# 84 kept table-group pairs in six spans; vectors in halves; sums, relus and x moved between engines

## The edit

- `SPANS` goes from seven spans to six: the first has two groups instead of one, and 84 (kept table, group) pairs are looked up by matmuls instead of 80. Units go from 640 to 672, those ahead of the dense work from 48 to 96; fetched pairs go from 168 to 166, indirect DMAs from 1344 to 1328.
- `SHARES` gives other shares of the units to the twelve stages; `SUMS_AT` caps how many sums VectorE makes at each stage, five of them at stage 6 (first top layer).
- The even and the odd tables' vectors go into two contiguous halves of `vec`, so that a placing writes neighbouring columns; the order of the top layer's weights follows on the host. The two halves of a placing are laid among the stage's units.
- The relus and the making of x move from VectorE to ScalarE.

```diff
-SPANS = ((1, 6), (2, 4), (3, 4), (3, 6), (3, 4), (2, 6), (2, 6))
+SPANS = ((2, 6), (3, 4), (3, 6), (3, 4), (3, 6), (2, 6))
-SHARES = (1, 1, 2, 2, 2, 2, 1, 1, 1, 1, 1, 1)
+SHARES = (3, 3, 9, 9, 9, 9, 2, 2, 2, 2, 2, 2)
+SUMS_AT = (1, 0, 1, 1, 1, 1, 5, 1, 0, 1, 1, 0)
-US_HEAD, US_PAIR, US_SPLIT, US_STEP, US_DENSE, US_MARGIN = 6.0, 10.1, 18.0, 6.4, 30.0, 14.0
+US_HEAD, US_PAIR, US_SPLIT, US_STEP, US_DENSE, US_MARGIN = 6.0, 10.1, 24.0, 6.4, 30.0, 14.0
...
-            landed_at_stage.append(min(max(landed, needed), len(fetches)))
+            before = landed_at_stage[-1] if landed_at_stage else int((at - US_HEAD - US_MARGIN) / US_PAIR)
+            landed_at_stage.append(min(max(min(landed, before + SUMS_AT[stage]), needed, before), len(fetches)))
...
             def place_low(g, n):
                 octet = octets[n]
-                at = slice(1 + 2 * octet[0], 1 + 2 * octet[-1] + 1, 2)
+                at = slice(1 + octet[0], 1 + octet[-1] + 1)
                 act.wait_ge(turned, 2 * g + n + 1)
-                for half in range(2):
-                    last = act.activation(vec[half * dim:(half + 1) * dim, :, at].rearrange("p b k -> p k b"),
-                                          work_ps[0:dim, 0:len(octet), half * dim:(half + 1) * dim], ACT.Copy)
-                last.then_inc(placed_low, 1)
+                for unit_range, halves in spread(g, n, (0, 1)):
+                    for half in halves:
+                        last = act.activation(vec[half * dim:(half + 1) * dim, :, at],
+                                              work_ps[0:dim, 0:len(octet), half * dim:(half + 1) * dim].rearrange("p k b -> p b k"),
+                                              ACT.Copy)
+                    if 1 in halves:
+                        last.then_inc(placed_low, 1)
+                    kept_units(unit_range.start, unit_range.stop)
...
+            def relu_top1(g):
+                act.wait_ge(top1_done, g + 1)
+                act.activation(th1[:, :, :], work_ps[:, 0:4, :], ACT.Relu).then_inc(top1_relu, 1)
...
+            def make_x(g):
+                act.wait_ge(bot3_done, g + 1)
+                act.activation(x_sb[0:dim, :], work_ps[0:dim, 6, :], ACT.Relu, bias=bb2_sb[:, 0:1])
+                for half in range(2):
+                    last = act.activation(vec[half * dim:(half + 1) * dim, :, 0],
+                                          work_ps[0:dim, 6, half * dim:(half + 1) * dim], ACT.Relu, bias=bb2_sb[:, 0:1])
+                last.then_inc(x_ready, 1)
...
             def place_high(g, n):
                 octet = octets[n]
-                at = slice(2 + 2 * octet[0], 2 + 2 * octet[-1] + 1, 2)
+                at = slice(1 + tables // 2 + octet[0], 1 + tables // 2 + octet[-1] + 1)
...
-                if n == "top1":
-                    dve.wait_ge(top1_done, g + 1)
-                    dve.tensor_scalar(th1[:, :, :], work_ps[:, 0:4, :], 0.0, None, ALU.max).then_inc(top1_relu, 1)
```

More of the change, by code:

```diff
@@ L115, in units_after_stage, with z_samples, spread @@
         return units_before[g * STAGES + stage + 1]
[L117 to L121, removed]
+    def z_samples(g, samples, other):
+        samples = samples if span_of[g] < len(spans) - 1 else samples[:2] or other[:2]
+        return [(r, q) for r in samples for q in range(4)]
+    def spread(g, stage, work):
+        begin, end = units_before[g * STAGES + stage], units_after_stage(g, stage)
         parts = max(1, end - begin)
         for n in range(parts):
-            yield range(begin + n, min(begin + n + 1, end)), copies[len(copies) * n // parts:len(copies) * (n + 1) // parts]
+            yield range(begin + n, min(begin + n + 1, end)), work[len(work) * n // parts:len(work) * (n + 1) // parts]
     landed_at_stage = []
@@ L413, in place_low @@
                 octet = octets[n]
-                at = slice(1 + 2 * octet[0], 1 + 2 * octet[-1] + 1, 2)
+                at = slice(1 + octet[0], 1 + octet[-1] + 1)
                 act.wait_ge(turned, 2 * g + n + 1)
-                for half in range(2):
-                    last = act.activation(vec[half * dim:(half + 1) * dim, :, at].rearrange("p b k -> p k b"),
-                                          work_ps[0:dim, 0:len(octet), half * dim:(half + 1) * dim], ACT.Copy)
-                last.then_inc(placed_low, 1)
+                for unit_range, halves in spread(g, n, (0, 1)):
[6 more added lines that the diff above has]
+                    kept_units(unit_range.start, unit_range.stop)
             def copy_z(g, turn):
-                for n, (unit_range, copies) in enumerate(z_shares(g, turn, ACT_SAMPLES, DVE_SAMPLES)):
+                for n, (unit_range, copies) in enumerate(spread(g, 2 + turn, z_samples(g, ACT_SAMPLES, DVE_SAMPLES))):
                     kept_units(unit_range.start, unit_range.stop)
@@ L428, in copy_z, with relu_top2, relu_bottom1, relu_bottom2 @@
                 last.then_inc(z_copied_act, 1)
+            def relu_top1(g):
+                act.wait_ge(top1_done, g + 1)
+                act.activation(th1[:, :, :], work_ps[:, 0:4, :], ACT.Relu).then_inc(top1_relu, 1)
+            def relu_top2(g):
+                act.wait_ge(top2_done, g + 1)
+                for m in range(kt2):
+                    last = act.activation(th2[:, m, :], work_ps[:, 4 + m, :], ACT.Relu, bias=tb1_sb[:, m:m + 1])
+                last.then_inc(top2_relu, 1)
+            def relu_bottom1(g):
+                act.wait_ge(bot1_done, g + 1)
+                act.activation(bh1[:, :, :], work_ps[:, 0:4, :], ACT.Relu).then_inc(bot1_relu, 1)
+            def relu_bottom2(g):
+                act.wait_ge(bot2_done, g + 1)
+                for m in range(kb2):
+                    last = act.activation(bh2[:, m, :], work_ps[:, 4 + m, :], ACT.Relu, bias=bb1_sb[:, m:m + 1])
+                last.then_inc(bot2_relu, 1)
+            def make_x(g):
[5 more added lines that the diff above has]
+                last.then_inc(x_ready, 1)
             def finish(g):
@@ L448, in _ @@
                     split_parts(k + 1, parts * r // units_per_half, parts * (r + 1) // units_per_half)
+            act.wait_ge(bot_loaded, 16 * 7)
+            relu_bottom1(0)
+            relu_bottom2(0)
+            make_x(0)
             act.wait_ge(top_loaded, 16 * 7)
@@ L451, in _ @@
                 place_low(g, 0)
-                after_stage(g, 0)
                 place_low(g, 1)
-                after_stage(g, 1)
                 for turn in range(turns):
                     copy_z(g, turn)
+                relu_top1(g)
                 after_stage(g, 6)
+                relu_top2(g)
                 after_stage(g, 7)
@@ L460, in _ @@
                 after_stage(g, 8)
-                after_stage(g, 9)
-                after_stage(g, 10)
-                after_stage(g, 11)
+                if g + 1 < groups:
+                    relu_bottom1(g + 1)
+                    after_stage(g, 9)
+                    relu_bottom2(g + 1)
+                    after_stage(g, 10)
+                    make_x(g + 1)
+                    after_stage(g, 11)
         @block.vector
@@ L536, in place_high @@
                 octet = octets[n]
-                at = slice(2 + 2 * octet[0], 2 + 2 * octet[-1] + 1, 2)
+                at = slice(1 + tables // 2 + octet[0], 1 + tables // 2 + octet[-1] + 1)
                 dve.wait_ge(turned, 2 * g + n + 1)
[L539 to L542, removed]
+                for unit_range, halves in spread(g, n, (0, 1)):
+                    for half in halves:
+                        last = dve.tensor_copy(vec[half * dim:(half + 1) * dim, :, at],
+                                               work_ps[dim:P, 0:len(octet), half * dim:(half + 1) * dim].rearrange("p k b -> p b k"))
+                    if 1 in halves:
+                        last.then_inc(placed_high, 1)
+                    kept_units(unit_range.start, unit_range.stop)
             def copy_z(g, turn):
-                for n, (unit_range, copies) in enumerate(z_shares(g, turn, DVE_SAMPLES, ACT_SAMPLES[::-1])):
+                for n, (unit_range, copies) in enumerate(spread(g, 2 + turn, z_samples(g, DVE_SAMPLES, ACT_SAMPLES[::-1]))):
                     kept_units(unit_range.start, unit_range.stop)
@@ L552, in copy_z @@
                     last.then_inc(z_copied_dve, 1)
-            def relu(n, g):
-                if n == "top1":
-                    dve.wait_ge(top1_done, g + 1)
-                    dve.tensor_scalar(th1[:, :, :], work_ps[:, 0:4, :], 0.0, None, ALU.max).then_inc(top1_relu, 1)
[L558 to L578, removed]
             dve.wait_ge(base_made, 1)
@@ L628, in _ @@
             dve.memset(vec[:, :, vectors:Q], 0.0).then_inc(consts_set, 1)
[L629 to L633, removed]
             for g in range(groups):
@@ L644, in _ @@
                         copy_z(g, stage - 2)
[L645 to L651, removed]
+                    else:
                         kept_units(units_before[g * STAGES + stage], units_after_stage(g, stage))
```

(3 more changed lines are left out.)

## The computation

```python
x = dense_x                                     # (2048, 13)
for W, b in bot:                                # 13 -> 512 -> 256 -> 64
    x = jax.nn.relu(x @ W.T + b)
E = jax.vmap(lambda tab, ix: tab[ix].sum(axis=1), in_axes=(0, 1), out_axes=1)(emb_tables, sparse_idx)
Tcat = jnp.concatenate([x[:, None, :], E], axis=1)          # 27 vectors of 64 per sample
Z = jnp.einsum('bim,bjm->bij', Tcat, Tcat)
li, lj = np.tril_indices(T + 1, k=-1)
R = jnp.concatenate([x, Z[:, li, lj]], axis=1)              # 64 + 351 = 415
h = R
for i, (W, b) in enumerate(top):                # 415 -> 512 -> 256 -> 1
    h = h @ W.T + b
    h = jax.nn.sigmoid(h) if i == len(top) - 1 else jax.nn.relu(h)
```

## Baseline

| | |
|---|---|
| median of 3 runs | 1742.5 us |
| the profiled execution, its own time | 1741.1 us |
| its span in the trace | 1739.3 us |
| TensorE (PE) busy | 1396.8 us (80%) |
| VectorE (DVE) busy | 1175.7 us (68%) |
| ScalarE (ACT) busy | 993.1 us (57%) |
| GpSimd (POOL) busy | 1276.2 us (73%) |
| granted TensorE clock, mean | 0.918 |
| shares of the chain that ended last | PE 41%, ACT 20%, DVE 16%, POOL 9%, issue 9%, DMA 4% |

### One profiled run, no edit

The page is one execution under the profiler, slowest core; times in us unless marked ns, Lnnn a source line. Parts: engine busy times, 40 slices in busy tenths (PEclk is TensorE's granted clock), DMA queues, the critical chain, the costliest instruction groups (busy, mean ns, idle before and its releaser), DMA issues.

```text
span 1739.3 us, 34689 instructions
## 1 busy us (share of the span) xinstructions
PE 1396.8 (80%) x13592; PEld 1071.5 (62%) x13592; DVE 1175.7 (68%) x2259; ACT 993.1 (57%) x1900; POOL 1276.2 (73%) x1353
## 2 busy tenths in 40 slices
PE   3567668898888988888897878787878788888965
PEld 1333346676766767666675767675757676666764
DVE  6677777778687676867766564656565656677644
ACT  3455555747557475665746574656465655657422
POOL 7777777777777777777777777777776767677772
PEclk9777879999999999999998998898989898999976
DMA  6766766554244334334334323324444434455310
GB/s 174 269 221 223 240 231 208 195 180 139 83 138 139 91 130 128 104 128 139 120 101 131 90 82 94 127 83 138 139 139 134 138 129 142 136 194 181 96 27 9
DMA packets 69115, 243.17 MB, mean 140 GB/s; under 512 B 26735, under 2 KB 37759, under 8 KB 59598
## 3 DMA queue, kind: packets, MB, share of 16 engines
q1 hardware_dynamic: 23620, 167.20, 26.4%
q0 software_dynamic: 43008, 44.13, 12.7%
q10 hardware_dynamic: 2326, 29.64, 4.1%
HBM read 211.95 MB, written 28.91 MB: 138 GB/s over the span
## 4 chain that ended last, share of the span: by engine, by line
PE 41%; ACT 20%; DVE 16%; POOL 9%; issue 9%; DMA 4%; SPq 0%; ACTq 0%; POOLq 0%; DVEq 0%
PE kept_ps L684 18%; POOL fetched L345 9%; ACT counts L365 9%; ACT z L427 9%; PE count_ps L666 6%; DVE counts L488 6%; PE work_ps L768 5%; DMA vec<-in_kept_rows 4%; PE work_ps L753 4%; DVE vec L540 2%; DVE sums L496 2%; DVE vec L502 2%; PE work_ps L798 1%; PE work_ps L776 1%; DVE table L507 1%
## 5 line engine op out<-in xcount | busy, mean ns | idle before, releaser
L345 POOL DMA_INDIRECT fetched<-in_emb,row_ids x1344 | 1274.7, 948 | 430.6 <-issue 406.1
L365 ACT ACTIVATE counts<-count_ps 128x784 bf16<-128x784 f32 (+1 forms) x640 | 581.7, 909 | 551.5 <-PE count_ps L666 540.1
L684 PE MATMUL kept_ps<-table,counts 128*128 128x192 bf16 x7840 | 813.1, 258 | 6.4 <-DVE table L507 5.2
L684 PEld LDWEIGHTS kept_ps<-table,counts 128*128 128x128 bf16 x7840 | 657.5, 102 | 137.1 <-issue 131.0
L488 DVE CAST counts<-count_ps 128x784 bf16<-128x784 f32 (+1 forms) x640 | 555.1, 867 | 228.8 <-PE count_ps L666 205.7
L666 PE MATMUL count_ps<-code_mask,lo_mask 32*128 32x392 bf16 x2560 | 237.2, 350 | 120.5 <-DVE counts L488 90.1
L427 ACT ACTIVATE z<-work_ps 32x56 f32<-32x56 f32 x896 | 230.3, 257 | 12.9
L666 PEld LDWEIGHTS count_ps<-code_mask,lo_mask 32*128 32x128 bf16 x2560 | 77.8, 91 | 244.7 <-issue 219.3
L480 DVE TENSOR_SCALAR code_mask<-ramp,kept_code 128x392 bf16<-128x392 f16 x640 | 216.5, 339 | 0.0
L496 DVE TENSOR_REDUCE sums<-fetched 128x128 f32<-128x512 f32 x168 | 171.2, 1026 | 3.7 <-DMA fetched<-in_emb,row_ids 3.6
L753 PE MATMUL work_ps<-vec 64*128 64x112 f32 x896 | 73.2, 310 | 63.4 <-ACT z L427 63.4
(11 more groups left out here) (62 smaller groups left out, 607.1 us busy)
## 6 DMA issues: line engine op xcount, KB each, us to landing
table<-split_rows SPq DMA_DIRECT2D x60, 2352.0 KB
split_rows<-table ACTq DMA_DIRECT2D x12, 2352.0 KB, 9.2
fetched<-in_emb,row_ids POOLq DMA_INDIRECT x1344
vec<-in_kept_rows SPq DMA_DIRECT2D x84, 224.0 KB, 3.1
tw0z_sb<-in_tw0z SPq DMA_DIRECT2D x1, 1792.0 KB
row_ids<-in_sparse_idx SPq DMA_DIRECT2D x1, 660.0 KB, 9.6
bw_sb<-in_bw ACTq DMA_DIRECT2D x1, 512.0 KB
tw_sb<-in_tw SPq DMA_DIRECT2D x1, 512.0 KB
```

What stands on the lines that cost most here:

```text
L345: pool.indirect_dma_start(out=fetched[:, n % FETCH_RING, t, l, :], out_offset=None, in_=emb_rows, in_offset=bass.IndirectOffsetOnAxis(ap=r ...
L365: act.activation(counts_to(v, 0, act_banks(v)), counts_from(0, act_banks(v)), ACT.Copy).then_inc(low_copied, 1)
L684: last = pe.matmul(kept_out(at), counts[:, i % 2, c, :], table[:, k % 2, c, :], start=(at % 2 == 0 and h == 0 and c == 0), stop=(h == 1 an ...
```

## Expected

GpSimd's fetches were to set the end, compute close behind: 16 fetches fewer at 1.25 us save 20 us, ending near 1695 us without waits or 1718 with today's; some 10 us of waiting gives 1709 us, range 1690 to 1740.

## Measured

Run time went down by 2.5%.

The changed kernel takes 1698.36 us (median of 4 runs, 1697.67 to 1699.38) beside 1742.93 us for the kernel before (4 runs, 1741.3 to 1744.33): a ratio of 0.9745, 95% interval 0.9728 to 0.9762, faster by 44.6 us.

What follows compares the result with a forecast made beforehand.

Steps and rivals of the forecast that it cites:

- The fetch path without a standstill: GpSimd's fetches issued back to back, 1.25 us each: last issue starts at 1662 us, span ends near 1695 us.
- The standstill: GpSimd's waiting for sums between fetches: 23.4 us before the change, some 10 us expected after it.
- the compute path was hardly shorter than the fetches: Kernel before: the two paths end close together; TensorE waits only 23.6 us for sums ahead of its transposes.
- The first phase: Stretch ahead of the dense work, 96 units instead of 48: 5 to 7 us more per half table, 60 to 85 in all.
- The dense stages: Stages of 14 groups with units: sums moved into VectorE's idle time and cheaper placings give 5 to 7 us per group, 70 to 100 us.
- The predicted compute path: Work of the engines other than GpSimd: estimated to end about 15 to 45 us earlier than before the change.
- five sums beside the first top layer: Five sums per group moved into VectorE's idle time ahead of the first relu, 8.7 us per group, 139.5 us in all.
- The way to the slower side: Front grows about 100 us, dense work returns 3 us per group, compute ends near 1760 us; chance of slower 0.15.

## Review

### Why the prediction was right, and which of its terms missed

The main cause: the kernel ends when the later of two paths does, GpSimd's fetches and the compute of the other engines, and the change shortened both. The last fetch started at 1706.7 us before and starts at 1665.1 us after, and 32 us follow it in either kernel; these 41.6 us are nearly all of the measured 44.6 (42.2 between the spans of the two profiled executions). They are 16 fetches fewer, at 1.25 us each, and 22.5 us of GpSimd standing still before a full ring. That the compute had to come down with them is shown by the new spans alone: there the last fetch starts as early, at 1664.2 us, and the kernel takes 1747.8 us.

**The fetch path without a standstill.** The prediction put the last fetch at 1662 us and the end near 1695 us; the trace shows 1665.1 and 1697.1. Right, and the runs bear out the mechanism: with the old seven spans put back under the rest of the change (16 fetches more) the last fetch started 34.3 us later, 33.4 of them made up of 20 us of fetches and 13.4 us more standstill, and the kernel took 1731.2 us.

**The standstill.** The prediction left some 10 us of it; 0.9 us were measured. This is the step that failed, and most of the way from the predicted 1709 us to 1698.4. It had priced the standstill without asking what makes it. GpSimd stands still when the ring is full, the buffer of 8 pairs that it fills and VectorE's sums empty; so it is a matter of where the sums stand in VectorE's order, and of how far they fall behind later (the drift). The kernel plans that order from an estimate, 18 us for each of twelve half tables: the dense work was planned to start at 6 + 2 x 10.1 + 12 x 18 = 242 us, and started at 263. So VectorE made its sums late from the start (6.6 of 8 ring slots taken at 300 us), and after 4.5 slots at 800 us and 6.4 at 1300 us the drift filled the ring near 1400 us. With that one number of the kernel before raised from 18 to 20 us, and nothing else changed, the standstill fell from 23.4 to 1.5 us and the kernel took 1729.0 us, although the drift was there as well (6.3 slots at 1400 us). In that run compute set the end, at 1731.2 us of span beside 1739.3: that the compute path was hardly shorter than the fetches, as the prediction said, was right. The changed kernel plans 314 us and starts at 305, and half a slot is taken at 1480 us.

**The first phase.** The prediction said 60 to 85 us longer; it was 41.7 us. The missed term is the price of a unit (the counting of a quarter of a table half for one group): I had put 1.25 to 1.75 us on each of 48 more units, and 0.9 us were measured. TensorE's granted clock was 0.82 over the 263 us before and is 0.94 over the 305 us after, between its two levels of 1.2 and 2.4 GHz, with TensorE busy 62% of the phase before and 70% after. A matmul of counts with tables took 137 ns of busy time there before (80.5 us for 588) and takes 106 ns now (124.9 us for 1176). At the old 137 ns the 1176 matmuls would take some 36 us more, an estimate from these rows, and of the size of the miss. All three kernels traced with 48 units ahead of the dense work were granted 0.79 to 0.82 there, and all five with 96 units 0.93 to 0.96; that the clock made the units cheap is argued from this, and was not tried by itself.

**The dense stages.** The prediction said 70 to 100 us back, 5 to 7 us per group. With half of the fetches left out, so that compute alone sets the end, the changed kernel has a span of 1629.3 us; with the new spans alone, where compute sets the end as well, it is 1742.3 us. 105 of these 113 us lie in the dense work: 7.5 us per group, a little above the range. The run left out half of the fetch traffic, and its first phase was 7.7 us shorter as well, so 7.5 us may be too much. The predicted compute path, 15 to 45 us shorter than before (10 to 65 by the prediction's own terms at their ends), is 110 us shorter by this measure, or 102 beside the 1731.2 us at which compute set the end of the kernel before with its one number raised; and the fetches set the end with up to 68 us to spare. The mechanism (five sums beside the first top layer) is borne out: with the new spans and the new order alone (a cap on the sums at each stage, and other shares of the units) VectorE idled 77.2 us ahead of the first relu instead of 139.5, and the kernel took 1702.4 us, with fetches setting the end. With the new spans, the cheaper placings and the relus on ScalarE, but the old order, it took 1711.2 us, with compute still setting it by some 10 us. The order suffices by itself and the moves nearly do; the parts of each, and how much room each would have by itself, were not measured apart; nor was the cap on sums tried without the new shares of units.

**The way to the slower side.** The prediction named a first phase that grows and dense stages that return little. It is what the new spans do alone: the last fetch starts at 1664.2 us, the full gain of the fetch path, yet the kernel takes 1747.8 us, 0.26% more than the kernel before (0.06% to 0.46%). The danger was real, and smaller than the 100 us given: the first phase grew by 41.2 us there.

Left open: with the old spans and their estimate of 18 us put back under the rest of the change, the standstill came early (13.1 us between 300 and 400 us). The kernel before has the same estimate and as full a ring at 300 us, and stood still for 0.3 us there; so the estimate alone does not make it, and what in the new stages adds to it was not tried.

### What to carry to other kernels

Where two paths end close together, price each alone, by a run in which the other cannot set the end; taking away from one shows only down to the other (22 us of standstill removed by one number gave 17 us of run time, 42 us of fetch path removed by the spans alone gave nothing). An engine with a fixed order that serves a ring should be planned from measured start times: count what the producer has issued and the consumer has freed at a few moments, early and late. Here 3 pairs more in the ring at 300 us were 22 us of standstill 1100 us later, as the drift after them took up the rest of the ring. Read an engine whose busy share is 74% by the spacing of its instructions, not by the share.

### What the runs showed of the hardware

GpSimd's fetches start every 1.25 us in every stretch without a standstill, 0.95 us of it shown as busy and 0.30 us as issue: it is full at a busy share of 74%. The last fetch's rows landed 2.4 us after its start, some 1.4 us after the end of the 0.95 us shown for it. The Trainium skill, "Perfetto Trace Analysis", section "DMA Instruction — SWDGE (GPSIMD)", says that the interval shown for such a DMA is the making of its descriptors and not the moving of data; these traces agree, by those 1.4 us.

Placings that write eight neighbouring columns took 662 ns on ScalarE and 694 ns on VectorE for 64x512, where every write had been 128 bytes from the last they took 1054 and 1036 ns; they now read PSUM 512 bytes apart, and that is hardly dearer than a relu of as many neighbouring elements (598 ns on ScalarE, 692 ns on VectorE). So it was the strided write that cost. The Trainium skill, "SBUF — State Buffer", section "Door 1: The DMA port swizzle (why `[64,N]` ≈ `[32,N]`)", states that SBUF has lines of 16 bytes and that an access which goes to a new line pays; the placings agree for writes, with 1054 and 1036 ns against 662 and 694.

TensorE was granted 0.82 of its clock in a first phase with waits for tables and 0.94 in one with twice the units (busy 62% and 70% of it); 48 more units made that phase 42 us longer, 0.9 us each.
